# The last attention's values product as one float32 matmul over unsplit operands

**Profiler page.** How to read it: one execution, slowest core, us unless ns; L and a number is a source line. 1 busy time by engine, 2 the same in 40 slices (tenths; PEclk the granted TensorE clock), 3 DMA queues, 4 the chain that set the end, 5 groups by cost and what they waited for, 6 DMA issues and landing times. The chain is left out here.

```text
span 2357.6 us, 30457 instructions
## 1 busy us (share of the span) xinstructions
PE 2278.5 (97%) x10960; PEld 1839.4 (78%) x10960; DVE 1178.1 (50%) x2058; ACT 989.7 (42%) x2598; POOL 852.1 (36%) x696
## 2 busy tenths in 40 slices
PE   7999999999999998999999998989999999998999
PEld 5888888888888876777977775667888888886887
DVE  6332323232332348996144445667666666666322
ACT  5534344343434336554365555544443334433000
POOL 3332232313232216774033321425544445443341
PEclk9999999999999999999999999999999999999999
DMA  4121111202021003221001001121101111001111
GB/s 155 34 62 37 40 45 32 59 19 72 19 63 37 23 5 113 72 63 41 14 28 28 24 5 70 53 65 41 46 23 35 34 45 46 23 19 42 49 51 38
DMA packets 54252, 104.05 MB, mean 44 GB/s; under 512 B 7392, under 2 KB 8928, under 8 KB 53984
## 3 DMA queue, kind: packets, MB, share of 16 engines
q1 hardware_dynamic: 51088, 91.20, 12.9%
q0 software_dynamic: 3024, 11.01, 1.5%
HBM read 100.09 MB, written 2.10 MB: 43 GB/s over the span
## 5 line engine op out<-in xcount | busy, mean ns | idle before, releaser
L64 PE MATMUL ps<-all_xn_hi,l_wq_hi 128*128 128x512 f32 x608 | 249.0, 410 | 2.9 <-POOL l_wq_lo L1529 2.7
L64 PE MATMUL ps<-l_wo_hi,l_heads_hi 128*128 128x512 f32 x608 | 248.1, 408 | 2.0 <-DVE l_heads_lo L2173 1.1
L68 PE MATMUL ps<-all_xn_lo,l_wq_hi 128*128 128x512 f32 x608 | 241.0, 396 | 0.0
L67 PE MATMUL ps<-all_xn_hi,l_wq_lo 128*128 128x512 f32 x608 | 240.3, 395 | 0.0
L67 PE MATMUL ps<-l_wo_hi,l_heads_lo 128*128 128x512 f32 x608 | 237.7, 391 | 0.0
L68 PE MATMUL ps<-l_wo_lo,l_heads_hi 128*128 128x512 f32 x608 | 237.4, 390 | 0.0
L774 POOL TENSOR_TENSOR all_h<-all_h,l_recip 128x512 f32<-128x512 f32 x64 | 66.6, 1040 | 323.4 <-DVE l_recip L1040 320.6
L1695 ACT ACTIVATE all_h<-all_h,l_neg_max 128x128 f32<-128x128 f32 x256 | 99.8, 393 | 179.1 <-DVE l_neg_max L1776 179.0
L1030 DVE TENSOR_TENSOR all_h<-ps,l_bias 128x512 f32<-128x512 f32 x64 | 44.2, 690 | 239.9 <-PE ps L841 173.0
L1543 POOL TENSOR_TENSOR l_q<-l_straight,l_crossed 128x512 f32<-128x512 f32 x64 | 83.1, 1298 | 160.0 <-DVE l_crossed L1733 159.3
L64 PEld LDWEIGHTS ps<-all_xn_hi,l_wq_hi 128*128 128x128 f32 x608 | 114.6, 189 | 31.5 <-POOL l_wq_lo L1529 5.6
(11 more groups left out here) (288 smaller groups left out, 5673.3 us busy)
## 6 DMA issues: line engine op xcount, KB each, us to landing
l_stage<-in_l_wq SPq DMA_DIRECT2D x76, 256.0 KB, 2.6
l_stage<-in_l_wo SPq DMA_DIRECT2D x76, 256.0 KB, 2.6
l_stage<-in_l_wv SPq DMA_DIRECT2D x43, 256.0 KB, 2.6
l_stage<-in_l_wk SPq DMA_DIRECT2D x43, 256.0 KB, 2.7
moe_stage<-in_experts SPq DMA_DIRECT2D x32, 256.0 KB, 2.6
glu_w<-in_glu_w POOLq DMA_DIRECT2D x14, 512.0 KB, 3.9
glu_scales<-in_glu_scale SPq DMA_DIRECT2D x7, 512.0 KB, 3.7
glu_stage<-in_glu_w POOLq DMA_DIRECT2D x7, 512.0 KB, 3.9
```

The costliest lines, as they stand in the source:

```text
L64: ins = nc.tensor.matmul(out, wh, xh, start=first, stop=False)
L67: nc.tensor.matmul(out, wl, xh, start=False, stop=False)
L68: return nc.tensor.matmul(out, wh, xl, start=False, stop=last)
```

**Old kernel.**

- median of 3 runs: 2358.34 us (2358.04 to 2360.87)
- profiled execution, own time: 2359.35 us
- its span: 2357.6 us
- TensorE matmuls, busy: 2278.5 us (97%)
- TensorE weight loads, busy: 1839.4 us (78%)
- VectorE, busy: 1178.1 us (50%)
- ScalarE, busy: 989.7 us (42%)
- GpSimd, busy: 852.1 us (36%)
- mean granted clock of TensorE: 0.988 of full speed

**Reference program.**

```python
q = (query @ wq).reshape(bs, s, N_Q_HEADS, D_K).transpose(0, 2, 1, 3)
k = (key @ wk).reshape(bs, s, N_KV_HEADS, D_K).transpose(0, 2, 1, 3)
v = (value @ wv).reshape(bs, s, N_KV_HEADS, D_V).transpose(0, 2, 1, 3)
q = _rope(q)
k = _rope(k)
scale = jnp.sqrt(jnp.float32(D_K))
qg = q.reshape(bs, N_KV_HEADS, g, s, D_K)
scores = jnp.einsum('bhgqd,bhkd->bhgqk', qg, k) / scale
masked = jnp.where(mask[:, None, None].astype(bool), scores, -1000000000.0)
w = jax.nn.softmax(masked, axis=-1)
out = jnp.einsum('bhgqk,bhkd->bhgqd', w, v)
out = out.reshape(bs, N_Q_HEADS, s, D_V).transpose(0, 2, 1, 3).reshape(bs, s, N_Q_HEADS * D_V)
return out @ wo
```

**Patch.** The probabilities `probsT` and the values `v` of the last attention become single float32 tiles instead of pairs. ScalarE copies them from PSUM as before, now as float32, and VectorE's subtractions for the low halves are gone with the semaphores between the two engines. The values product is one float32 matmul in place of the three that `product` makes. The heads, which it writes, are still split into a pair for the output projection.

```diff
@@ -1429,9 +1429,9 @@
         stage = t.sb("stage", [P, STAGES, D])
         q, k = t.sb("q", [dh, NJ, HALF]), t.sb("k", [dh, 2, HALF])
         straight, crossed = t.sb("straight", [P, 2, HALF]), t.sb("crossed", [P, 2, HALF])
-        valuesT, v = t.sb("valuesT", [dh, HALF]), t.pair("v", [P, 2, HB * dh])
+        valuesT, v = t.sb("valuesT", [dh, HALF]), t.sb("v", [P, 2, HB * dh])
         probs = G.h
-        probsT = t.pair("probsT", [P, NJ, HB * P])
+        probsT = t.sb("probsT", [P, NJ, HB * P])
         heads = t.pair("heads", [dh, H_RING, NJ * P])
         neg_max, sums, recip = (t.sb(n, [P, NJ, HB]) for n in ("neg_max", "sums", "recip"))
         cos, sin, q_cos, q_sin = (t.sb(n, [P, P]) for n in ("cos", "sin", "q_cos", "q_sin"))
@@ -1443,10 +1443,10 @@
         table_in, mask_in, masked, scaled = t.sem("table_in"), t.sem("mask_in"), t.sem("masked"), t.sem("scaled")
         xn_turned, xn_hi, xn_out = t.sem("xn_turned"), t.sem("xn_hi"), t.sem("xn_out")
         job_done, crossing, rotated_out = t.sem("job_done"), t.sem("crossing"), t.sem("rotated_out")
-        values_out, v_hi, v_ready = t.sem("values_out"), t.sem("v_hi"), t.sem("v_ready")
+        values_out, v_ready = t.sem("values_out"), t.sem("v_ready")
         scored, score_free, soft, max_ready = t.sem("scored"), t.sem("score_free"), t.sem("soft"), t.sem("max_ready")
         exp_done, recip_ready, probs_ready = t.sem("exp_done"), t.sem("recip_ready"), t.sem("probs_ready")
-        turned, turned_hi, turned_out = t.sem("turned"), t.sem("turned_hi"), t.sem("turned_out")
+        turned, turned_out = t.sem("turned"), t.sem("turned_out")
         headed, heads_hi, heads_out = t.sem("headed"), t.sem("heads_hi"), t.sem("heads_out")
         projected, added = t.sem("projected"), t.sem("added")
         ahead, rest = Scales(t, G, 0), Scales(t, G, 1)
@@ -1634,10 +1634,8 @@
                     bank_turned(step)
                     pe.wait_ge(turned_out, g * HEADS + NJ * (half + 1))
                     pe.wait_ge(v_ready, g * 2 + half + 1)
-                    last = product(nc, G.ps[:, turn_bank(step), :],
-                                   at(v, ALL, half, slice(n * dh, (n + 1) * dh)),
-                                   at(probsT, ALL, ALL, slice(n * P, (n + 1) * P)), True, True)
-                    last.then_inc(headed, 1)
+                    nc.tensor.matmul(G.ps[:, turn_bank(step), :], v[:, half, n * dh:(n + 1) * dh],
+                                     probsT[:, :, n * P:(n + 1) * P], start=True, stop=True).then_inc(headed, 1)
                 elif kind == "O":
                     if m == 0:
                         pe.wait_ge(w_ready, g * NW + NY + NJ)
@@ -1685,7 +1683,7 @@
                     if kind == "V":
                         nc.scalar.copy(valuesT[:], bank).then_inc(values_out, 1)
                     else:
-                        nc.scalar.copy(v[0][:, half, :], bank).then_inc(v_hi, 1)
+                        nc.scalar.copy(v[:, half, :], bank).then_inc(v_ready, 1)
                 elif kind == "J":
                     ahead.scalar_ahead(a, n)
                 elif kind == "E":
@@ -1697,7 +1695,7 @@
                     last.then_inc(exp_done, 1)
                 elif kind == "T":
                     a.wait_ge(turned, g * HEADS + i + 1 + P_RING)
-                    nc.scalar.copy(probsT[0][:, n, :], G.ps[:, turn_bank(step), :]).then_inc(turned_hi, 1)
+                    nc.scalar.copy(probsT[:, n, :], G.ps[:, turn_bank(step), :]).then_inc(turned_out, 1)
                 elif kind == "A":
                     a.wait_ge(headed, g * B + m + 1)
                     a.wait_ge(projected, g * B + m + 1)
@@ -1758,11 +1756,6 @@
                         G.xn[0][:, :, cols].bitcast(F32), ALU.subtract).then_inc(xn_out, 1)
                 elif kind in KINDS:
                     rotate(step)
-                elif kind == "U":
-                    bank = G.ps[:, PROJ + job_no[step] % 2, :]
-                    dve.wait_ge(v_hi, g * 2 + half + 1)
-                    nc.vector.tensor_tensor(v[1][:, half, :], bank, v[0][:, half, :].bitcast(F32), ALU.subtract
-                                            ).then_inc(v_ready, 1)
                 elif kind == "J":
                     ahead.vector_ahead(dve, n)
                 elif kind == "S":
@@ -1777,10 +1770,6 @@
                 elif kind == "N":
                     dve.wait_ge(exp_done, g * HEADS + i + 1)
                     nc.vector.reciprocal(recip[:, n, :], sums[:, n, :]).then_inc(recip_ready, 1)
-                elif kind == "T":
-                    dve.wait_ge(turned_hi, g * HEADS + i + 1)
-                    nc.vector.tensor_tensor(probsT[1][:, n, :], G.ps[:, turn_bank(step), :],
-                                            probsT[0][:, n, :].bitcast(F32), ALU.subtract).then_inc(turned_out, 1)
                 elif kind == "A":
                     dve.wait_ge(heads_hi, g * B + m + 1)
                     nc.vector.tensor_tensor(heads[1][:, m % H_RING, :], G.ps[:, turn_bank(step), :],
```

**Effect.** The kernel needs nearly the same time, 0.33% more.

The changed kernel takes 2366.74 us (median of 7 runs, 2365.96 to 2370.86) where the kernel before takes 2359.94 us (7 runs). The ratio of the two is 1.0033, with a 95% interval of 1.0021 to 1.0045: slower by 5 to 11 us. The profiled execution took 2368.30 us, with a span of 2366.5 us.

What follows compares the result with a forecast made beforehand. TensorE was taken to bound the last attention, so work taken from VectorE is off the path. The terms 11.5 - 0.7 - 1.5 = +9.3 us gave 2367.6 us, 8 times in 10 between 2364.3 and 2370.5 us.

Steps and rivals of the forecast that it cites:

- TensorE bounds the phase: Last attention, 1600 to 2150 us: TensorE sets the pace, busy 544.2 of 550 us, at most 5.8 us of it waits.
- The price of 0.18 us for each product: Values product on TensorE: plain takes 0.86 us against 0.68 us split; 64 products cost +11.5 us.
- The gain of 0.7 us for no longer entering the split form: Values product's first split matmul averages 402 ns, the second 391; longer records should hide this, saving 0.7 us over 64.
- The term of 1.5 us for shorter waits: Last attention: turned probabilities ready 0.7 us earlier shorten TensorE's waits for heads, at entry and tail, by about 1.5 us.
- 2.2 us of give-back: Last attention: the gains of 0.7 us (split entry) and 1.5 us (shorter waits), taken off the 11.5 us.
- The strongest case for the other side: Last attention: plain product at split pace, freed VectorE removes half of 5.8 us waits; near 2355 us; chance of faster 0.03.

**Why the prediction was right in the total, and wrong about where the give-back came from.**

**The cause of the slowdown is TensorE's time for the values product.** One product was three split matmuls of 0.227 us, 0.68 us together. The plain float32 matmul leaves two records of 0.43 us, 0.86 us together. With the plain matmul put in while VectorE kept all its subtractions, the stretch from the first to the last values product took 547.21 us, as in the changed kernel, against 539.22 us before. With the subtractions removed while the split matmuls stayed, it took 539.22 us. The matmul accounts for all of the +7.99 us between these two starts, and VectorE for none. The Trainium skill (FP8 and Floating Point Precision, TensorE Precision Notes) says that true float32 is four passes through the array, high and low halves crossed. The trace shows only two records and no passes, but the time fits: 0.86 / 4 = 0.215 us for a pass, close to the 0.227 us of each split matmul. By that rule the split form is cheaper because it leaves the low-times-low product out, three matmuls against four passes; no run here tests this reason.

**That TensorE bounds the phase was right.** It was busy for 544.2 of 550 us, and 14 matmuls, 3.2 us of work, added where no wait follows made the phase 3.3 us longer.

**The price of 0.18 us for each product was right.** I took it from the narrow attention, whose weights have 96 columns in place of 128. The record pitch of 0.430 us carried over. Measured from the matmul ahead of a product to the second one behind it, each product that stands ahead of no wait takes 0.15 to 0.19 us longer in the changed kernel, and 64 x 0.18 = 11.5 us is the gross cost.

**The gain of 0.7 us for no longer entering the split form was not there.** The first of the three records averages 402 ns and the second 391, and I took 64 times the difference for time of TensorE. But that difference is one of the records and hardly one of TensorE's time. Most of it comes from products that stand behind the short float32 matmuls of the scores. The last of these, and the product with what follows it, before and after:

```profile
2007.98 0.28 PE L1622 MATMUL ps<-l_k,l_q 128*128 128x128 f32 x1
2008.01 0.48 PE L64 MATMUL ps<-l_probsT_hi,l_v_hi 128*128 128x512 f32 x1
...
2009.03 0.40 PE L67 MATMUL ps<-all_xn_hi,l_wq_lo 128*128 128x512 f32 x1
```

```profile
2012.91 0.28 PE L1622 MATMUL ps<-l_k,l_q 128*128 128x128 f32 x1
2013.02 1.02 PE L1637 MATMUL ps<-l_probsT,l_v 128*128 128x512 f32 x2
...
2014.12 0.39 PE L67 MATMUL ps<-all_xn_hi,l_wq_lo 128*128 128x512 f32 x1
```

The first split record is 0.08 us longer than the others, but it also starts 0.03 us behind the last matmul of the scores, where the plain one starts 0.11 us behind it. Read from the product's own start, the product seems to cost only 0.08 us more (1.10 against 1.02). Read from the last matmul of the scores, which is the same work in both kernels, it takes 1.05 us before (2009.03 - 2007.98) and 1.21 us after (2014.12 - 2012.91): +0.16 us, nearly the full 0.18. There are nine such products, so what they save is less than 0.2 us in all.

**The term of 1.5 us for shorter waits had the wrong reason and the wrong size.** I expected the freed VectorE to bring its results 0.7 us earlier and so to shorten TensorE's waits for the split heads. Those waits did go down, from 1.1 to 0.7 us (0.5 + 0.2), but by as much with VectorE's subtractions kept in, and not at all with the subtractions removed and the split matmuls kept (0.7 + 0.4), so this too is the longer products' doing and not VectorE's. What gave time back in the phase was a wait of another kind, which I had passed over because it stood in the list with only 2.7 us: the query projection of each group waits for the last low half of its weights from GpSimd, 0.44 us behind two values products. GpSimd's line there is five subtractions in a row that don't depend on the values products. Its last one, before and after (start us, us):

```profile
1993.79 1.29 POOL L1529 TENSOR_TENSOR l_wq_lo<-l_stage,l_wq_hi 128x512 fp32r<-128x512 f32 x1 [0.18 <-POOL l_wq_lo L1529]
```

```profile
1998.73 1.27 POOL L1529 TENSOR_TENSOR l_wq_lo<-l_stage,l_wq_hi 128x512 fp32r<-128x512 f32 x1 [0.18 <-POOL l_wq_lo L1529]
```

It ends 1.76 us behind the start of the two products before (1995.08 - 1993.32) and 1.73 us after (2000.00 - 1998.27). GpSimd didn't get faster; TensorE works longer until the same moment. From the start of the two products to the query projection it is 1.80 us before (1995.12 - 1993.32) and 1.78 us after (2000.05 - 1998.27), so two products in each of seven groups cost nothing where they should cost 0.36 us: some 2.6 us given back over the seven. That it is this wait was tested. Two matmuls of 0.23 us added at that very place of the old order, in seven groups, were absorbed in the same way, with 0.19 us left of 3.2 us in all, while the same matmuls ahead of the third and fourth products, where no wait follows, cost their full length.

**The sum, term by term.** 11.5 us is the gross cost. From it go 2.6 us that fill the wait for the query weights. Two smaller waits are filled in the same way. The second product of the phase stands ahead of a wait for the rotated queries from GpSimd (1.3 us before, 0.9 after) and makes its surroundings 0.17 us shorter instead of 0.18 longer, 0.35 us; and three products of the last group, ahead of a wait for the heads, cost 0.32 us instead of 0.54, another 0.2 us. With the 0.2 us behind the scores that leaves about 8.2 us. The trace shows 7.99 us between the starts of the first and the last values product, and 0.19 us more for the last product itself. The first product starts 0.6 us earlier. Net, about +7.6 us; the forecast was +9.3, the timed runs say +6.8 by the medians and +5 to +11 by the interval. The forecast had 2.2 us of give-back and the trace shows 3.9, most of it in the wait for the query weights, which I had not priced. That the gains came out at about the right size for the total is in part luck: the price of the product was right, but most of what was taken off it came from a place that the sum did not hold.

**What the freed VectorE is worth outside the phase stays open.** From the first matmul of the key projection to the first values product it is 46.61 us before, 46.05 and 46.15 us in the two kernels without subtractions, 46.30 us in the one that has the plain matmul and the subtractions, and 46.75 us in the two with added matmuls. So up to half a microsecond may be VectorE's, by one execution of each kernel. The timed runs lean further: without the subtractions the median is 2.7 us lower with split matmuls (0.2 to 4.5 us by the interval) and 2.3 us lower with plain ones, where the intervals overlap. The traces place at most half a microsecond of this, and the rest has no cause on record.

**The strongest case for the other side fell at both of its steps.** It had the plain product at the pace of the split one and half of TensorE's waits gone through the freed VectorE. With 128 weight columns the plain product took 0.86 us, not 0.68, and with the subtractions gone and the split matmuls kept, the waits for the query weights (2.7 us) and for the heads (1.1 us) stayed as they were.

**What to carry to other kernels.**

Where TensorE bounds a phase, compare the forms of a float32 product by the distance between starts and not by the records' durations: here three split matmuls take 0.68 us and a plain one 0.86 us for 512 columns, while their records (390 and 592 ns) overlap. Where the kind of matmul changes, take the start of the matmul in front as the mark, since the first record of the new kind can start early and last longer without costing time. Then look at each place where the longer work is put. If it stands right ahead of a wait for something that it doesn't delay, it costs only what reaches beyond that wait, and saving work there would win as little. Count on nothing from a helper engine that is freed on the side until you find a wait of the bounding engine that it ended.

**What the runs showed of the hardware that I had not expected.**

The experts phase has the same instructions in all these kernels, but its length goes with how often TensorE's granted clock dips in it. The groups of the gate's first matmul say when the phase begins, 2164.4 us before and 2171.9 us after:

```profile
L64 PE MATMUL ps<-all_xn_hi,moe_gate_hi x8: 397/398/628, 2164.4 to 2170.8; 128*8 128x512 f32 x8
```

```profile
L64 PE MATMUL ps<-all_xn_hi,moe_gate_hi x8: 388/397/628, 2171.9 to 2178.2; 128*8 128x512 f32 x8
```

From there to the start of the last matmul it takes 188.87 us before and 188.85 to 188.88 us in the four experiments, but 190.27 us in the changed kernel's profiled execution. The end of the last attention and the begin of the experts phase in short stretches (us; busy us with instructions of TensorE, its weight loads, VectorE, ScalarE and GpSimd; then the granted clock, the share of DMA and GB/s), before and after:

```profile
2150.00:2160.00 10.00, 6.97 (x36) 5.80 (x34) 5.37 (x15) 3.13 (x6) 1.25 (x3) 0.83 0.24 66
2160.00:2165.00 5.00, 2.02 (x12) 1.11 (x12) 3.85 (x7) 3.94 (x7) 4.49 (x5) 0.99 0.46 138
2165.00:2170.00 5.00, 5.00 (x17) 1.65 (x15) 0.68 (x1) 0.00 (x0) 4.05 (x4) 0.67 0.38 105
```

```profile
2165.00:2170.00 5.00, 2.20 (x16) 1.69 (x16) 4.14 (x6) 3.93 (x7) 3.38 (x5) 1.00 0.63 203
2170.00:2175.00 5.00, 3.27 (x10) 0.98 (x9) 1.89 (x4) 1.87 (x2) 4.49 (x5) 0.67 0.33 107
2175.00:2180.00 5.00, 4.23 (x21) 1.52 (x19) 1.36 (x2) 0.00 (x0) 1.86 (x2) 0.99 0.35 105
2180.00:2185.00 5.00, 4.63 (x20) 3.69 (x20) 3.94 (x28) 0.21 (x1) 2.91 (x3) 0.69 0.01 2
```

Before, the granted clock averages 0.83 of full speed over 2150 to 2160 us, and 0.67 over 2165 to 2170 us, after a stretch with TensorE busy for 2.0 of 5 us; both are mixes of 1.2 and 2.4 GHz, and each is worth about 1.7 us of full speed. The first of the two dips lies ahead of the experts phase, among the short matmuls and waits of the norm. What it costs there the traces don't tell: from the last values product to the gate's first matmul it is 18.69 us with it, and 18.86 us in the changed kernel and 18.09 us in the run with matmuls added before the wait, both without one. In the changed kernel there are two dips of the same size, 0.67 and 0.69 over 5 us, but both lie in the experts phase, where TensorE has work: ahead of the first TensorE was busy for 2.2 of 5 us, ahead of the second for 4.2. One dip more in the phase, 5 x 0.31 = 1.55 us, is about the 1.4 us by which this execution is longer there. The experiment with the plain matmul and VectorE's subtractions spends the usual 188.88 us in the phase, so the plain matmul alone doesn't bring the second dip. What places it was not tried. In the seven timed runs of the changed kernel, the four with a mean granted clock of 0.990 took 2365.96 to 2366.74 us, and the three with 0.988 or 0.989, the profiled one among them, 2368.30 to 2370.86 us. So the median is one of a run at the higher mean clock, and I count those 1.4 us to this execution and not to the change.
